# A three-stage decoder block: the order of each engine's steps written out in tables

### Which function is being tuned?

```python
# 1: differential attention, 16 heads, two softmaxes of depth 16 each, values of depth 32
attn = softmax(q1 @ k1.T * s) @ v - lambda_full * softmax(q2 @ k2.T * s) @ v
attn = attn * rsqrt(mean(attn * attn, -1) + 1e-5) * subln_weight * (1 - LAMBDA_INIT)
x = layernorm(x + attn.reshape(...) @ Wo.T)
# 2: cross attention over CHANNELS: q from x, k and v from ctx (1x1 convolutions on 256 channels,
#    biases), 16 heads of depth 16, 512 x 512 scores for each
x = layernorm(x + Wo @ (softmax(q.T @ k * s) @ v) + bo)
# 3: FFN with weights rounded to -1, 0, 1 times mean(|W|)
x = layernorm(x + (silu(x @ wu.T) * (x @ wg.T)) @ wd.T)      # 2048 hidden
```

### What does the change do?

The formula, its constants and the lags go. A table holds the list of each of the five engines in full, as text, and a small function reads it. The set of steps is the same, and so is the code of each step, but for two waits on VectorE: the second operation of `R1B` (mean square of a group of heads) waits until GpSimd has read `msq` of the group before, and `R2` of the second half of the heads waits for `R2` of the first. Much of the order stays: `A:0.1.12` and `13` run ahead of `A:0.1.8` in both. Other places move. By the constants, `OTP 0 0` stood at turn 52.47 + 0.28, which is beside `S:0.2.20`; the table has it behind `S:0.2.31`. `OTP 1 0` stood at 89.48 + 0.28, beside `S:1.2.25`; the table has it behind `AV:1.2.31`. All four `DN 0 0` parts stood at 91.4 to 96.6, ahead of the last `AV` at 98.65; the table has two of them ahead of it and two behind. `AV` stood 3.5 turns behind `S` all through; in the table the distance varies from about 2 to 6.

```diff
-TIMES = {
-    "DN 1 0 step": 3.33, "DN 1 1 step": 0.97, "W X": 0.85, "W O": -0.18, ...
-    "ATP 0 0": 14.17, "ATP 1 0": 36.53, "OTP 0 0": 52.47, "OTP 1 0": 89.48,
...
-    "DN 0 0 step": 1.73, "DN 0 1": 99.42, "DN 0 1 step": 0.81, "close 1": 99.1, "UGP 1": 105.15, ...
-}
-LAG = {
-    "pe": {
-        "DN": -0.42, "FTP": 0.42, "S": -0.24, ... "AV": 0.16, ... "OTP": 0.28, ...
...
-def timed_steps():
...
-    for t, (b, st, c) in enumerate(TURNS):
-        for half in range(2):
-            at(t + tm["S half"] * half, ("S", b, st, c, half))
-        at(t + tm["SUB"], ("SUB", b, st, c))
-        at(t + tm[f"AV {b} {st}"], ("AV", b, st, c))
...
-STEPS = timed_steps()
-ORDER = {eng: [s for _, s in sorted(STEPS, key=lambda x: x[0] + lag.get(x[1][0], 0))] for eng, lag in LAG.items()}
+ORDER_TEXT = {
+    "pe": """
...
+        S:0.2.28.0-1 A:1.2.13 AV:0.2.24 S:0.2.29.0-1 S:0.2.30.0 A:1.2.14-15 S:0.2.30.1 S:0.2.31.0 A:1.2.16 S:0.2.31.1
+        T:1.2.0 A:1.2.17 OTP:0.0 AV:0.2.25 A:1.2.18-21 AV:0.2.26 A:1.2.22-23 AV:0.2.27 A:1.2.24 S:1.2.0.0 A:1.2.25
+        S:1.2.0.1 S:1.2.1.0 A:1.2.26 AV:0.2.28 A:1.2.27 AV:0.2.29 A:1.2.28 AV:0.2.30-31 S:1.2.1.1 S:1.2.2.0 AV:1.2.0
...
+        S:1.2.29.0 AV:1.2.24-26 S:1.2.29.1 S:1.2.30.0-1 AV:1.2.27 UGP:0.15 S:1.2.31.0-1 DN:0.0.0-1 AV:1.2.28-31
+        DN:0.0.2 OTP:1.0 DN:0.0.3 OTP:1.1 DN:0.1.0 OP2P:1.0-1 DN:0.1.1-2 FTP:1.0-1 DN:0.1.3 UGP:1.0-15 DN:1.0.0-3
+        DN:1.1.0-3
+    """,
+    "act": """
...
+ORDER = {eng: list(steps_of(text)) for eng, text in ORDER_TEXT.items()}
...
                     linked(s, 0, dve.tensor_tensor(sq, dst, dst, ALU.mult))
+                    n = s[1] * 4 + s[2]
+                    if n >= 1:
+                        dve.wait_ge(rms_done.sem, rms_done.at(("R1B", *divmod(n - 1, 4))))
                     linked(s, 1, dve.tensor_reduce(msq[:, :]..., sq, AX.X, ALU.add))
...
                     if half == 0:
                         dve.wait_ge(full.sem, full.at(("OTP", b - 1, 1) if b else ("ATP", NB - 1, 1)))
+                    else:
+                        dve.wait_ge(attn_done.sem, attn_done.at(("R2", b, 0)))
```

220 lines of the change are left out of this document (105 added, 115 removed), and 21 rows, old and new, of tables (LAG, TIMES).

### Where does the old version spend its time?

One profiled execution on the slowest core, in us unless ns is written; L12 is line 12 of the kernel. 1 busy time (PEld: TensorE's weight loads), 2 busy tenths in 40 slices (PEclk: granted clock), 3 DMA queues, 4 the chain that ended last, 5 costly groups with the idle time before them and its releaser, 6 DMA issues.

```text
span 426.4 us, 8267 instructions; the slowest of 8 cores (421.7 to 426.4 us)
## 1 busy us (share of the span) xinstructions
PE 329.3 (77%) x3232; PEld 204.5 (48%) x3232; DVE 278.2 (65%) x510; ACT 247.9 (58%) x441; POOL 224.5 (53%) x142
## 2 busy tenths in 40 slices
PE   0684488876887757769699777479999889989994
...
GB/s 182 295 177 103 111 305 130 211 198 99 255 170 137 84 54 105 114 55 99 37 68 94 177 112 158 153 52 52 2 2 2 2 0 2 26 27 2 0 2 49
DMA packets 18424, 41.60 MB, mean 98 GB/s; under 512 B 3409, under 2 KB 9554, under 8 KB 18002
## 3 DMA queue, kind: packets, MB, share of 16 engines
...
...
...
## 4 chain that ended last, share of the span: by engine, by line
PE 36%; DVE 20%; DMA 16%; ACT 13%; issue 9%; SPq 4%; POOL 1%; POOLq 0%; ACTq 0%; DVEq 0%
PE ps_f L620 8%; PE ps_f L810 6%; ACT area_prob L952 5%; DMA area_ops<-qk_l 4%; DVE mcol L1179 4%; DMA area_act<-in_wa 4%; PE ps_a L810 3%; DMA area_prob<-in_wa 3%; DMA area_ops<-mrow 3%; PE ps_v L768 3%; PE ps_s L810 2%; PE ps_s L737 2%; ACT area_act L881 2%; SPq L583 2%; PE ps_f L826 2%
## 5 line engine op out<-in xcount | busy, mean ns | idle before, releaser
L1018 POOL TENSOR_TENSOR area_prob<-area_prob 128x1024 f16<-128x1024 f32 x96 | 183.4, 1925 | 82.2 <-ACT area_prob L952 76.6
L952 ACT ACTIVATE area_prob<-ps_s 128x512 f32<-128x512 f32 x192 | 109.1, 625 | 21.6 <-PE ps_s L732 11.2
L1179 DVE TENSOR_REDUCE mcol<-ps_a 128x1 f32<-128x512 f32 x128 | 82.4, 682 | 22.1 <-PE ps_a L713 21.5
L768 PEld LDWEIGHTS ps_v<-values,area_prob 128*128 128x128 bf16 (+1 forms) x1536 | 55.5, 99 | 25.6 <-ACT sums L964 11.1
L768 PE MATMUL ps_v<-values,area_prob 128*128 128x33 f16 (+1 forms) x1536 | 58.7, 186 | 8.7 <-ACT sums L964 6.7
L713 PE MATMUL ps_a<-area_ops 126*128 126x512 f16 x128 | 50.6, 412 | 10.4 <-DVE mcol L1179 7.1
L737 PE MATMUL ps_s<-area_ops 128*128 128x512 f16 x128 | 47.6, 395 | 12.5 <-ACT area_prob L952 10.2
L1176 DVE TENSOR_REDUCE mcol<-ps_a 128x2 f32<-128x512 f32 x64 | 41.3, 682 | 11.5 <-PE ps_a L708 11.3
L732 PE MATMUL ps_s<-area_ops 128*128 128x256 f16 x128 | 24.6, 298 | 15.9 <-DMA area_ops<-mrow 9.6
...
L810 PE MATMUL ps_f<-fx_l,w 128*128 128x256 f16 x144 | 32.4, 272 | 0.0
L810 PE MATMUL ps_f<-fx_h,w 128*128 128x256 f16 x144 | 32.4, 272 | 0.0
...
...
## 6 DMA issues: line engine op xcount, KB each, us to landing
...
```

What stands on the lines that cost most here:

```text
L768: last = pe.matmul(ps_v[:, r * width:(r + 1) * width], part[:, col:col + P], rhs, start=start, stop=True, skip_group_check=True)
L952: act.activation(prob32[t % N32][:, half * BANK:(half + 1) * BANK], bank(s), ACT.Exp, scale=SCALE)\
L1018: pool.tensor_tensor(prob_lo[t % NPL], prob32[t % N32], prob_hi[t % N32], ALU.subtract)\
L1179: dve.tensor_reduce(mcol[:, g, n:n + 1], bank_a(s), AX.X, ALU.max).then_inc(a_free.sem, 1)
```

### How long did it take before?

| what | value |
|---|---|
| three timed runs | 426.64, 432.1 and 445.02 us; median 432.1 us |
| the profiled execution | span 426.4 us on its slowest core, its own time not listed apart |
| spans of the eight cores | 421.7 to 426.4 us, granted TensorE clock 0.926 to 0.939 |
| PE busy | 329.3 us, 77% of the span |
| VectorE (DVE) busy | 278.2 us, 65% |
| ScalarE (ACT) busy | 247.9 us, 58% |
| GpSimd (POOL) busy | 224.5 us, 53% |
| chain that ended last | PE 36%, DVE 20%, DMA 16%, ACT 13%, issue 9% |

### What was expected?

The prediction took no single engine to bound the kernel before the FFN, with TensorE nearly full from 280 us on. From about 429 us it summed 429 - 8 - 2 = 419 us, range 408 to 429 us.

### Did it help?

The edit saved 10.8% of the run time.

| | before | after |
|---|---|---|
| median of the runs | 432.06 us (426.64 to 445.02) | 383.71 us (380.80 to 384.31) |
| ratio | | 0.8922, 95% interval 0.8854 to 0.8991 |
| span of the profiled execution | 426.4 us | 381.6 us (its time 383.35 us) |
| PE busy | 329.3 us (77%) | 322.4 us (84%) |
| DVE, ACT, POOL busy | 278.2, 247.9, 224.5 us | 275.4, 249.6, 226.4 us |

The account below looks back on a forecast made before the run.

Parts of the forecast that it names:

- No engine is full before the FFN, and queues that run in order stand at steps whose inputs come a little later.: Before the FFN: no single engine bounds; TensorE is busy 29.54 and 29.03 of 40 us in two stretches, queues wait for inputs.
- Of 24.0 us in three named waits of TensorE (free score bank, maxima, bank of the value product) a third, 8 us, can be had.: TensorE's waits for score bank (10.2 us), maxima (7.1 us) and value product bank (6.7 us): a third counted, 8 us.
- 8 + 2 us in the sum: Whole forecast gain: 8 us from TensorE's three waits, 2 us from down products at the end of the attention.
- Two down products moved behind the last value product give 2 us.: End of the attention: two down products, about 1.8 us each, fill gaps behind the last value product; 2 us counted.
- From 280 us on at most 4.6 us in 40 are left, as TensorE is busy 35.41 us.: From 280 us on: TensorE is nearly full, so a new order can give at most 4.6 us in 40.
- The two added waits on VectorE cost nothing.: VectorE's two waits: about no cost, since what they wait for comes a group of heads or half a sequence earlier.
- The scores' lead of up to six turns is a part of the gain; taken too far it makes the kernel slower, up to 440 us.: Attention: scores lead value products by up to six turns, not 3.5; slower side about 440 us, chance 0.12 for over 2%.
- The stall that the prediction named on this side: Slower side: low-half buffers run out and GpSimd stalls before the late value product; about a third of 24 us given back.

### Why was the prediction wrong?

The measured cause, outright: the new order of the steps took out idle time of TensorE, 97.1 us before and 59.2 us after, that is 37.9 of the 44.8 us by which the profiled span fell; it did so stage by stage, and not by any one class of steps that was tried. With only stage 1 in the new order the kernel took 412.0 us (ratio 0.9604), with only what lies behind stage 1 in the new order 401.6 us (0.9343); the product, 0.8973, is the gain of the whole change, 0.8922 (0.8854 to 0.8991), within its interval. With the new order up to the last attention phase and the old one behind it, the kernel took 397.5 us. Within the stages no class tried carries the gain as a share of its own. With the closing steps of stage 1 at their old turns in the new tables the time was 417.5 us, with the weight passes at theirs 415.0 us, with the value products at theirs 430.3 us; with the value products alone in their new places in the old order it was 455.8 us, slower than before.

Point by point:

- *No engine is full before the FFN, and queues that run in order stand at steps whose inputs come a little later.* Right. In the 32 turns of stage 2 of sequence 0 TensorE was busy 69.48 of 87 us, and is busy 66.58 of 75 us. The way to look is the one that the Trainium skill, page "Perfetto Trace Analysis", section "Optimization Strategy", gives: within a regime, find the gaps on the engine in question and what releases them. The trace agrees, with the addition that here the other engines had such gaps in the same stretch: of the 87 us ScalarE was without work for 17.5 us, as long as TensorE.
- *Of 24.0 us in three named waits of TensorE (free score bank, maxima, bank of the value product) a third, 8 us, can be had.* This is the step that failed: waits of this kind were what the order took out, but the prediction sized the term at 8 us, and it was too small twice over. First the share. The reason for taking only a third was that some of the waits mirror a full ScalarE or VectorE, and none was full: in the 87 us above ScalarE was busy 69.55 us and VectorE 61.59 us. The three waits fell to 6.5 us, by 17.5 us. Second the base. The three are 24.0 of 60.8 us that the same list of TensorE's waits has between 60 and 350 us. Its other rows, waits for the DMA that brings the maxima, for other reductions and for the low halves of projections among them, fell from 36.8 to 23.7 us. Idle time of TensorE fell by 37.9 us in all, against 8 + 2 us in the sum. The windows had it in view: six windows of 40 us from 40 to 280 us gave 178 us of busy time in 240, so 62 us were open there, and 18.6 more in the first 40 us, which the prediction left out altogether; the first score came 6.7 us earlier.
- *Two down products moved behind the last value product give 2 us.* Right in its direction, its size not shown. Between the first gate products of the two sequences the time went from 85.8 to 78.2 us, and with the old order in this part alone it was 86.0 us. So the order of this part is worth some 7.6 us. The idle 1.46 us ahead of the last gate products are gone, as the prediction had it; no run moved the down products alone, so their share of the 7.6 us stays open.
- *From 280 us on at most 4.6 us in 40 are left, as TensorE is busy 35.41 us.* That held: 7.6 us came out of the 85.8 us just named, in which this rate allows 9.9 us. While scores run, gate products follow each other at 3.43 us in most rounds both before and after, for a reason that the prediction did not name: they share one PSUM bank, and each waits for the one before it to be read. The chain of before shows one round, and further down two products behind the last score, where the kernel deals them out over seven banks:

```profile
291.40 1.78 PE ps_f L810 x16
...
293.21 0.48 ACT tanh_b L980
...
293.71 0.43 DVE hid L1264
...
294.17 0.43 DVE hid L1266
294.60 0.05 issue
294.65 0.18 PE ps_f L634
294.83 1.78 PE ps_f L810 x16
...
377.27 1.77 PE ps_a L810 x16
...
379.04 1.77 PE ps_a L810 x16
```

  1.78 + 0.48 + 0.43 + 0.43 us, 0.18 us for the product with the bias (L634) and the small gaps make the 3.43 us from 291.40 to 294.83 us; with more banks the products follow at 1.77 us. Neither order got under 3.4 us with the one bank. What an order can do is fill the round: TensorE waited for this bank 14 times, 4.9 us in all, before, and 0.3 us after, and was busy 55.22 of the 56 us in which these products run (254 to 310 us of the kernel after). The same page and section of the Trainium skill say that one gap repeated through a stretch can mean too few buffers. The trace of before agrees with its 14 waits, and the trace after shows that here other work could stand in the gaps without a second bank.
- *The two added waits on VectorE cost nothing.* Right: VectorE has no idle time before any of the 8 reductions behind the first wait, and 0.2 us in all before the 4 reciprocals behind the second.
- *The scores' lead of up to six turns is a part of the gain; taken too far it makes the kernel slower, up to 440 us.* Neither half held as it was put. The lead is no cause by itself: put into the old order with its class it cost 27 us, and taken out of the new tables it cost 47 us. The stall that the prediction named on this side is there, but small: GpSimd waited for a value product to give back a low-half buffer once, 4.2 us, before, and five times, 8.9 us, after, and the kernel is 10.8% faster with it. Tables that don't fit the chip's durations may be what struck an order refitted here from mean durations (431.1 us in its one comparable execution, before 428.1 us); that this was its reason is not shown.

What stays open: which property of the lists makes them fit. That a class put back costs far more than its share of the gain is shown for three classes, with places taken over by score turns; another way to take them over may cost less. Only one class, the value products, was tried alone in its new places. The fit looks fine-grained, which is an estimate: counted in the lists, 46 of the 96 value products stand within half a turn of scores of their old place and 68 within one turn, and a turn in stage 2 is 2.3 us (75 us for 32). How the tables were found can't be read from a trace.
